# A selective scan filled, scanned and multiplied by half states instead of whole states

### What does this kernel compute?

```python
def mixer(x, W_in, b_in, W_dt1, b_dt1, W_dt2, b_dt2, A, D):
    BC = x @ W_in + b_in
    Bm, Cm = BC[..., :N], BC[..., N:]
    dt = clip(softplus((x @ W_dt1 + b_dt1) @ W_dt2 + b_dt2), 1e-07, 1e6)
    tmp = A * dt[..., None]
    A_bar = exp(tmp)
    B_barX = expm1(tmp) / tmp * dt[..., None] * Bm[:, :, None, :] * x[..., None]
    h = associative_scan((a1, b1), (a2, b2) -> (a1 * a2, a2 * b1 + b2), axis=1)
    return sum(h * Cm[:, :, None, :], axis=-1) + D * x

x = x + 0.5 * ffn(layernorm(x), weight, bias)     # operands quantised in blocks of 32
x = x + mixer(layernorm(x), ...)
x = x + 0.5 * ffn(layernorm(x), weight, bias)
```

### What was edited?

The loop has 32 half steps for a batch in place of 16 steps. In a half step the upper row tiles (r = 0) fill half state i while the lower ones (r = 1) fill half state i-1, so a half state is complete one half step later. Each half step waits for the one before it, and for the scan that frees its bank. Scan, C product and decays work on one half state at a time. Reductions stay one for a state, at the even half steps. The tables give places in half steps.

```diff
+STEPS = 2 * NSTATE
-PE_AT = dict(f1Q=6, f2Q=12, zT=4, yT=3, project=5, dt0=6, bc=7, dt1=7, f1T=8, cbT=8, f1P0=10, soft1=10,
-             soft2=10, f1P1=9, skip=12, f2T=14, f2P0=16, f2P1=17)
-DVE_AT = dict(stats_mix=0, stats_f1=0, moments=1, mixer0=4, mixer1=4, stats_f2=4, f1P0=11, clip=11, f1P1=10,
-              skip=13, f2P0=16, f2P1=18)
-ACT_AT = dict(step3=0, root=2, z=3, y=2, f1=3, zT=3, ch=5, dt0=6, bc=8, dt1=8, root2=3, soft=9, f1T=8, f2=9,
-              cbT=8, f2T=14, step1=12, step2=9)
-POOL_AT = dict(newton=1, deq1=5, cb=5, newton2=7, step0a=8, step0b=10, deq2=12, skip=13)
+PE_AT = dict(f1Q=13, f2Q=23, zT=9, yT=7, project=11, dt0=13, bc=15, dt1=14, f1T=17, cbT=18, f1P0=23, soft1=20,
+             soft2=20, f1P1=19, skip=25, f2T=27, f2P0=31, f2P1=31)
+DVE_AT = dict(stats_mix=0, stats_f1=1, moments=3, mixer0=8, mixer1=8, stats_f2=13, f1P0=25, clip=22, f1P1=20,
+              skip=26, f2P0=33, f2P1=33)
+ACT_AT = dict(step3=3, root=6, z=7, y=6, f1=8, zT=8, ch=11, dt0=14, bc=17, dt1=17, root2=16, soft=18, f1T=17,
+              f2=21, cbT=18, f2T=29, step1=25, step2=24)
+POOL_AT = dict(newton=2, deq1=12, cb=14, newton2=15, step0a=14, step0b=21, deq2=23, skip=24)
...
-            def product(b, n):
-
-                at = NSTATE * b + n
-                pool.wait_ge(scanned, 2 * at + 2)
...
-                nc.gpsimd.tensor_tensor(state[:, at % STATES], state[:, at % STATES],
...
+            def product(half_step):
+
+                at, k = half_step // HALVES, half_step % HALVES
+                n, g = at % NSTATE, at // C_GROUP
+                pool.wait_ge(scanned, half_step + 1)
+                pool.wait_ge(c_spread[g % 2], 16 * (g // 2 + 1))
+                nc.gpsimd.tensor_tensor(state[:, at % STATES, k], state[:, at % STATES, k],
+                                        c_sb[:, g % 2, n % C_GROUP], ALU.mult).then_inc(products, 1)
...
-            def decays(at):
+            def decays(half_step):
+
+                at, k = half_step // HALVES, half_step % HALVES
                 b, n, i = at // NSTATE, at % NSTATE, at % DECAYS
                 if n == 0:
-                    after(act, ("soft0", b))
-                    after(act, ("soft1", b))
-                wait(act, scanned, 2 * (at + 1 - DECAYS))
-                for k in range(HALVES):
-                    nc.scalar.activation(decay[:, i, k], dt_sb[:, b % 2, k], ACT.Exp,
-                                         scale=a_sb[:, k, n:n + 1]).then_inc(decay_ready, 1)
+                    after(act, (f"soft{k}", b))
+                wait(act, scanned, half_step + 1 - HALVES * DECAYS)
+                nc.scalar.activation(decay[:, i, k], dt_sb[:, b % 2, k], ACT.Exp,
+                                     scale=a_sb[:, k, n:n + 1]).then_inc(decay_ready, 1)
...
-            def scan(at):
-                i, s = at % DECAYS, at % STATES
-                dve.wait_ge(drive_filled, at + 1)
-                wait(dve, reduced, at + 1 - STATES)
-                for k in range(HALVES):
-                    dve.wait_ge(decay_ready, 2 * at + k + 1)
-                    nc.vector.tensor_tensor_scan(state[:, s, k], drive[at % 2][:, k], decay[:, i, k], 0.0,
-                                                 ALU.add, ALU.mult).then_inc(scanned, 1)
+            def scan(half_step):
+
+                at, k = half_step // HALVES, half_step % HALVES
+                dve.wait_ge(fill_steps, half_step + 2)
+                if k == 0:
+                    wait(dve, reduced, at + 1 - STATES)
+                dve.wait_ge(decay_ready, half_step + 1)
+                nc.vector.tensor_tensor_scan(state[:, at % STATES, k], drive[at % 2][:, k], decay[:, at % DECAYS, k],
+                                             0.0, ALU.add, ALU.mult).then_inc(scanned, 1)
...
-            def fill(at, phase):
-
-                c, n, i = at // NSTATE, at % NSTATE, at % 2
-                g, m = n // C_GROUP, n % C_GROUP
-                if phase == 0:
-                    builds = TILES if g < 1 else TILES * C_GROUP
-                    pe.wait_ge(step_ready[g], builds * (c + 1))
-                    wait(pe, scanned, 2 * (at - 1))
-                else:
-                    pe.wait_ge(first_half_done, at + 1)
+            def fill_step(step):
+
+                wait(pe, fill_steps, step)
+                wait(pe, scanned, step - 3)
                 for j in range(TILES):
                     for r in range(2):
-                        width = SPAN if 2 * j + r < 2 * TILES - 1 else Q
+                        at, k = (step - r) // HALVES, (step - r) % HALVES
+                        if not 0 <= at < NSTATE * BATCHES:
+                            continue
...
                         for h in range(2):
-                            k = r ^ h ^ phase
-                            low = (2 * j + r) * Q
-                            last = nc.tensor.matmul(drive[i][half(h), k, low:low + width],
+                            last = nc.tensor.matmul(drive[at % 2][half(h), k, low:low + width],
                                                     z[half(r), c % 2, j, h * P + k * Q:h * P + (k + 1) * Q],
                                                     step_in[half(r), g, j, m, 0:width],
-                                                    start=phase == 0 and j == 0, stop=phase == 1,
+                                                    start=r == 0 and j == 0, stop=r == 1 and j == TILES - 1,
                                                     skip_group_check=True)
-                last.then_inc(first_half_done if phase == 0 else drive_filled, 1)
+                last.then_inc(fill_steps, 1)
...
             for b in range(BATCHES + 1):
-                for n in range(NSTATE):
-                    at = NSTATE * b + n
-                    more = at + 1 < NSTATE * BATCHES
-                    if more:
-                        fill(at + 1, 0)
-                    if LAG <= at < NSTATE * BATCHES + LAG:
+                for s in range(STEPS):
+                    at = NSTATE * b + s // HALVES
+                    if STEPS * b + s + 3 <= STEPS * BATCHES:
+                        fill_step(STEPS * b + s + 3)
+                    if s % HALVES == 0 and LAG <= at < NSTATE * BATCHES + LAG:
                         reduce(at - LAG)
-                    if more:
-                        fill(at + 1, 1)
```

More of the change, by code:

```diff
@@ L62, with batch_of @@
 TWO_AHEAD = ("stats_f1", "f1", "f1Q", "deq1", "f1T", "f1P0", "f1P1")
-def batch_of(item, at, b, n):
-    own = b - at // NSTATE
-    if n != at % NSTATE or not 0 <= own < BATCHES:
+def batch_of(item, at, b, s):
+    own = b - at // STEPS
+    if s != at % STEPS or not 0 <= own < BATCHES:
         return None
@@ L244, in macaron_kernel, with states_filled @@
         out_rows = out.rearrange("b (j p) c -> b p j c", p=P)
+        def states_filled(count):
+            return 2 * count + 1 if count > 0 else 0
         def wait(engine, semaphore, value):
@@ L282, in keep_c @@
                 after(sp, ("project", c))
-                wait(sp, products, NSTATE * (c - 1))
+                wait(sp, products, STEPS * (c - 1))
                 sp.dma_start(c_rows[c % 2], ch_sb[RANK + NSTATE:CH, c % 2, :]).then_inc(c_kept, 16)
@@ L289, in spread_c @@
                 k = c * (NSTATE // C_GROUP) + g
-                wait(sp, products, C_GROUP * (k - 1))
+                wait(sp, products, HALVES * C_GROUP * (k - 1))
                 sp.dma_start(c_sb[:, k % 2], c_rows[c % 2, g * C_GROUP:(g + 1) * C_GROUP, :]
@@ L413, in build_steps @@
                 after(pool, ("bc", c))
-                wait(pool, drive_filled, NSTATE * (c - 1) + C_GROUP * (g + 1))
+                wait(pool, fill_steps, states_filled(NSTATE * (c - 1) + C_GROUP * (g + 1)))
                 for j in tiles:
@@ L438, in _ @@
             for b in range(BATCHES + 1):
-                for n in range(NSTATE):
+                for s in range(STEPS):
                     if b < BATCHES:
-                        product(b, n)
-                    if b == 0 and n == 0:
+                        product(STEPS * b + s)
+                    if b == 0 and s == 1:
                         add_skip(0)
-                    c = batch_of("newton", POOL_AT["newton"], b, n)
+                    c = batch_of("newton", POOL_AT["newton"], b, s)
                     if c is not None:
                         newton_pair(c + 1)
-                    c = batch_of("deq1", POOL_AT["deq1"], b, n)
+                    c = batch_of("deq1", POOL_AT["deq1"], b, s)
                     if c is not None:
                         dequantise(c, quant1)
-                    c = batch_of("cb", POOL_AT["cb"], b, n)
+                    c = batch_of("cb", POOL_AT["cb"], b, s)
                     if c is not None:
                         c_times_b(c)
-                    c = batch_of("newton2", POOL_AT["newton2"], b, n)
+                    c = batch_of("newton2", POOL_AT["newton2"], b, s)
                     if c is not None:
                         newton_two(c)
```

(118 more changed lines are left out.)

25 lines of the change are left out of this document (13 added, 12 removed).

### What does the profiler show before the change?

How to read it: one execution, slowest core, us unless ns; L and a number is a source line. 1 busy time by engine, 2 the same in 40 slices (tenths; PEclk the granted TensorE clock), 3 DMA queues, 4 the chain that set the end, 5 groups by cost and what they waited for, 6 DMA issues and landing times.

```text
span 1101.9 us, 46741 instructions
## 1 busy us (share of the span) xinstructions
PE 963.7 (87%) x20737; PEld 622.5 (56%) x20737; DVE 864.2 (78%) x1207; ACT 795.4 (72%) x1831; POOL 786.0 (71%) x628
## 2 busy tenths in 40 slices
PE   7869888979989897998989899898979989898886
PEld 6645555646555564655556465554646555564555
DVE  6248797978789697978969787897978789697973
ACT  2468886986868698786869868686977868687721
POOL 2227878687867768786786878678687867769880
PEclk8888999998989899998989989899999989899999
DMA  2202221321214132221413212132322213122211
GB/s 60 97 2 80 77 87 74 118 79 60 99 41 129 67 120 79 65 94 41 133 65 119 78 62 98 41 119 78 119 79 72 87 41 127 51 101 79 98 41 39
DMA packets 28573, 87.99 MB, mean 80 GB/s; under 512 B 3090, under 2 KB 19924, under 8 KB 20180
## 3 DMA queue, kind: packets, MB, share of 16 engines
q1 hardware_dynamic: 28372, 85.00, 22.1%
HBM read 76.07 MB, written 8.91 MB: 77 GB/s over the span
## 4 chain that ended last, share of the span: by engine, by line
PE 41%; DVE 32%; ACT 16%; issue 10%; POOL 0%; DMA 0%; DVEq 0%; POOLq 0%; ACTq 0%
DVE state L827 17%; PE drive L1040 13%; PE y_acc L1055 11%; ACT decay L582 5%; ACT step_in L572 4%; PE scratch L939 3%; DVE np_stats L747 3%; PE scratch L922 3%; DVE scratch L687 3%; PE scratch L1009 2%; PE scratch L983 2%; DVE x L791 2%; DVE f_code L696 2%; ACT f_rows L510 2%; DVE n_stats L747 2%
## 5 line engine op out<-in xcount | busy, mean ns | idle before, releaser
L427 POOL TENSOR_TENSOR state<-state,c_sb 128x1024 f32<-128x1024 f32 x256 | 602.6, 2367 | 170.3 <-DVE state L827 148.0
L827 DVE TENSOR_TENSOR_SCAN state<-drive,decay 128x512 f32<-128x512 f32 x512 | 590.5, 1204 | 104.4 <-PE drive L1040 102.5
L1040 PEld LDWEIGHTS drive<-step_in,z 64*64 64x64 f32 x16384 | 330.3, 141 | 266.9 <-issue 191.0
L1040 PE MATMUL drive<-step_in,z 64*64 64x65 f32 (+1 forms) x16384 | 351.7, 227 | 35.4 <-DVE state L827 33.0
L582 ACT ACTIVATE decay<-dt_sb,a_sb 128x512 f32<-128x512 f32 x512 | 335.2, 711 | 13.6 <-DVE dt_sb L809 7.1
L1055 PE MATMUL y_acc<-state,diag_inv_a 64*64 64x512 f32 x2048 | 285.4, 627 | 1.2 <-POOL state L427 0.6
L572 ACT ACTIVATE step_in<-diff,bc_rows 128x65 f32<-128x65 f32 x768 | 200.7, 338 | 1.3 <-PE drive L1040 1.3
L527 ACT ACTIVATE f_deqT<-scratch 128x512 f32<-128x512 f32 x64 | 35.0, 595 | 179.5 <-PE scratch L922 179.5
L939 PE MATMUL scratch<-w_ffnT,f_deqT 128*128 128x256 f32 x512 | 132.4, 403 | 0.0
L939 PEld LDWEIGHTS scratch<-w_ffnT,f_deqT 128*128 128x128 f32 x512 | 95.1, 196 | 26.5 <-issue 15.5
L392 POOL TENSOR_TENSOR f_rows<-f_code,f_scale 128x1024 f32<-128x1024 fp8e4 x31 | 59.2, 1910 | 67.9 <-DVE f_code L696 67.9
(11 more groups left out here) (112 smaller groups left out, 860.1 us busy)
## 6 DMA issues: line engine op xcount, KB each, us to landing
c_sb<-c_rows SPq DMA_DIRECT2D x64, 1024.0 KB, 5.3
x_in<-x SPq DMA_DIRECT2D x16, 512.0 KB, 6.6
out<-x SPq DMA_DIRECT2D x16, 512.0 KB, 3.7
c_rows<-ch_sb SPq DMA_DIRECT2D x16, 32.0 KB, 2.2
w_rows<-weight SPq DMA_DIRECT2D x1, 256.0 KB, 4.2
bias_raw<-bias SPq DMA_DIRECT2D x1, 128.0 KB, 4.4
w_ch<-W_dt SPq DMA_DIRECT2D x1, 64.0 KB
w_dt<-W_dt SPq DMA_DIRECT2D x1, 64.0 KB
```

The lines of the kernel that those rows point to most:

```text
L427: nc.gpsimd.tensor_tensor(state[:, at % STATES], state[:, at % STATES], c_sb[:, k % 2, n % C_GROUP].unsqueeze(1) .broadcast_to([P, HALVES, ...
L827: nc.vector.tensor_tensor_scan(state[:, s, k], drive[at % 2][:, k], decay[:, i, k], 0.0, ALU.add, ALU.mult).then_inc(scanned, 1)
L1040: last = nc.tensor.matmul(drive[i][half(h), k, low:low + width], z[half(r), c % 2, j, h * P + k * Q:h * P + (k + 1) * Q], step_in[half(r), ...
```

### What were the times without the change?

| | |
|---|---|
| time, median of 3 runs | 1101.74 us (1101.29 to 1103.37) |
| profiled execution: its time, its span | 1103.72 us, 1101.9 us |
| TensorE matmul busy | 963.7 us (87%) |
| VectorE busy | 864.2 us (78%) |
| ScalarE busy | 795.4 us (72%) |
| GpSimd busy | 786.0 us (71%) |
| mean granted TensorE clock | 0.945 |
| chain that ended last | PE 41%, DVE 32%, ACT 16%, issue 10% |

### What was predicted before the run?

The prediction took the kernel as bound by TensorE and VectorE taking turns, neither full. Places save 48 us, new fill waits cost 16, net 32 us: 1070 us, range 1040 to 1102; faster 0.77, same 0.06, slower 0.17.

### What happened to the run time?

New time over old: 0.9459, so faster.

The changed kernel takes 1043.57 us (1040.36 to 1046.01) against 1102.55 us: ratio 0.9459, 95% interval 0.9425 to 0.9493. That is 59 us less where 32 us were forecast; the time lies inside the forecast range, 4 us above its low end. Ratios leave out any execution more than 1.5% above the fastest of its kernel; medians do not.

A forecast was written before the change was run, and what follows sets the result against it.

The forecast's parts named there:

- TensorE's wait at the skip weights: Step 12: TensorE sits 3.75 us until the second quantisation's codes are written; VectorE then pays 1.49 us; wait predicted to go.
- VectorE's wait for softplus: The clip waits 4.54 us for softplus behind an FFN product; moving FFN products was counted as 1.5 us a batch.
- new waits between fill steps: Every fill step waits for the one before, about 0.3 us; five bare gaps make 24 us, partly hidden, charged 16.
- the two terms for the places: Moved quantisation/skip weights and moved FFN products around softplus: together about 3 us a batch off VectorE's path, 48 us.
- The price of one gap: A fill step waiting for the one before costs about 0.3 us, taken from the wait behind a first phase.
- The way to the other side: Strongest counter-case: all 256 new waits cost 0.3 us, 77 us against 48, ending near 1131 us; slower 0.17.

### Why was the prediction right in its way and too small?

The forecast of 1070 us (1040 to 1102) had the direction, and named the wait that mattered most. Its sum took 24 us off for TensorE's wait at the skip weights and 24 us for VectorE's wait for softplus, and charged 16 us for new waits between fill steps: 32 us, against the measured 59 us. That the time still lies in the range, 4 us above its low end, is owed to the width of the range and not to the sum.

- **Main cause: TensorE's clock behind a wait, 25 to 34 of the 59 us.** Once a batch TensorE stood 3.75 us at the skip weights, waiting for the codes of the second quantisation, and the next 4 us ran at a granted clock of 0.60 and 0.55. Filling that wait with products of zeros, and moving nothing, took the kernel before from 1102.6 to 1068.4 us (ratio 0.9692). In the changed kernel the quantisation stands two half steps ahead of the skip weights, and of the wait 1.05 us are left, for the sum of an FFN product. A kernel that keeps whole states and takes only the new places, as near as whole steps allow, took 1064.5 us; of the 38.9 us that its span lost, 32.8 are TensorE busy time, with the same instructions at a mean clock of 0.970 in place of 0.945.
- **The step that missed by most: the handover by half states, counted as cost only.** The forecast charged 16 us for it. With nearly the same places and the same mean clock (0.970 whole, 0.971 half) it took the time from 1064.5 to 1043.6 us: TensorE's idle time fell by 48.9 us, its busy time rose by 27.2 us, and the span fell by the difference, 21.7 us. That is 37 us from the forecast's charge, more than the 27 us by which the whole sum fell short; the two terms for the places, 48 us together, brought 38.9. Some of the 21.7 us may be finer places, which only half steps can hold; no run parts the two. At the old places the handover gave nothing once the wait was filled (1068.4 us whole, 1068.0 us half): TensorE's standing (idle time, the products of zeros counted in) fell by 19.0 us there, and its own work grew by 19.2. So it needs the new places; why the standing falls by so much more with them no run took apart.
- **The wait at the skip weights: right wait, wrong cost.** The forecast priced it by what VectorE lost behind it, 1.5 us x 16 = 24 us, and treated TensorE's rate as fixed. VectorE's 1.5 us were a wait for a fill that ran at the low clock. Filling the wait gave 34 us. Moving the skip weights one step later gave 25 us, close to the 24, but partly by luck: TensorE's waits for scans grew by 28 us at the same time.
- **The price of one gap was right, the charge too low.** A fill step that waits for the one before with nothing between costs 0.32 us (about 0.3 forecast), and a batch has five such pairs, as counted: 0.32 x 5 x 16 = 26 us of TensorE time, near the 27.2 us by which its busy time rose. The forecast charged 16, taking the rest to be hidden under VectorE's scans. The way to the other side, all 256 gaps bare, did not come.
- **The softplus term came, and another wait came with the half states.** VectorE's wait for softplus (at the clip of its result) fell from 74.7 to 47.6 us, 27 us where 24 were forecast. The places did that: with whole states and the new places it fell to 34.2, with half states at the old places it stayed at 73.8. VectorE's wait for the sums of FFN products rose from 19.6 to 51.8 us, and that came with the half states: 56.1 us with them at the old places, 20.7 us without them at the new ones. The forecast had no term for it. VectorE's waits for a drive, the input of a scan, fell in return: from 102.5 to 92.4 us with the new places, and to 22.4 with the half states on top.

Two ways through the runs give the clock the same share. Places first: 39 us with whole states at the new places, 33 of them the clock, and 21 with half states on top. Clock first: 34 us with the wait filled, nothing with half states at the old places, and 24 with the new places on top, though the mean clock is lower there (0.971 against 0.984); these 24 are TensorE standing 36 us less, against 12 us more of work. A third way gives the clock less: half states at the old places brought 9 us, the filling of their wait 25, the new places 24. The runs don't price the second quantisation's place inside the changed kernel by itself: moved back by two half steps it cost 100 us, but the FFN transposes then waited for its dequantisation too.

### What carries over to other kernels?

Price a wait of TensorE by its length and by the granted clock of the microseconds behind it. Here the second part alone was worth 34 us of 1102, and work that does nothing, put into the wait, shows it in one run. Price a finer handover by both sides: what its extra waits cost (27 us of TensorE's time here) and the standing that it takes away (49 us with the new places, 19 us with the old ones). Try a move of work again after such a change: with half states the same move of the skip weights that saved 25 us before saved none. When places of one kernel are carried to another, look first for the wait that the rounding made.

### What did the hardware show beyond expectation?

The clock fell after short waits too: from 1.00 (2.4 GHz) to 0.50 (1.2 GHz) behind a wait of 2.81 us in the half steps at the old places, and in the changed kernel behind gaps of 0.38 and 1.05 us within 3 us, as these windows of TensorE in the changed kernel show:

```profile
413.00:415.00 2.00, 1.62 (x57) 1.00 0.88 324
415.00:417.00 2.00, 0.95 (x35) 1.00 0.39 160
417.00:419.00 2.00, 2.00 (x46) 0.74 0.03 8
419.00:421.00 2.00, 2.00 (x41) 0.50 0.00 0
421.00:423.00 2.00, 2.00 (x44) 0.90 0.00 0
```

It did not fall behind every such gap: with whole states at the new places a wait of 1.32 us at the skip weights left the next 16 us at 1.00. Products of zeros held the clock: with the wait filled, a window of 2 us in which TensorE did nothing else, and the 8 us behind it, stood at 1.00.
